# Weighing two of every four attention tiles in three float32r products, in a three-layer kernel

**Trace summary.** How to read it: one execution, slowest core, us unless ns; L and a number is a source line. 1 busy time by engine, 2 the same in 40 slices (tenths; PEclk the granted TensorE clock), 3 DMA queues, 4 the chain that set the end, 5 groups by cost and what they waited for, 6 DMA issues and landing times. The chain is left out here.

```text
span 2589.3 us, 32444 instructions
## 1 busy us (share of the span) xinstructions
PE 2373.7 (92%) x9556; PEld 1287.8 (50%) x9556; DVE 1771.7 (68%) x2206; ACT 1238.4 (48%) x1615; POOL 1544.7 (60%) x906
## 2 busy tenths in 40 slices
PE   7589999999999999999999958999999999976674
PEld 5334444444444444444444325767767676753454
DVE  7675766676667666766676335888888888879213
ACT  3213333434443333334434427877777777746320
POOL 0016666666666666666666735888888888874000
PEclk9869999999999999999999979999999999988895
DMA  6712222122212221222222211111111111103479
GB/s 193 200 45 67 67 81 72 60 75 81 78 53 76 82 79 53 81 78 81 59 68 63 68 55 28 36 28 36 36 38 35 30 36 36 28 23 131 146 252 265
DMA packets 174388, 200.71 MB, mean 78 GB/s; under 512 B 23432, under 2 KB 108240, under 8 KB 172560
## 3 DMA queue, kind: packets, MB, share of 16 engines
q1 hardware_dynamic: 150080, 178.76, 24.0%
q10 hardware_dynamic: 24208, 20.72, 2.5%
HBM read 159.18 MB, written 40.11 MB: 77 GB/s over the span
## 5 line engine op out<-in xcount | busy, mean ns | idle before, releaser
L490 PE MATMUL att<-probs,hv_tiles 128*128 128x512 f32 x2048 | 1019.6, 619 | 0.0
L577 ACT ACTIVATE probs<-scores 128x1024 f32<-128x1024 f32 x512 | 524.5, 1024 | 863.9 <-PE scores L485 863.9
L611 DVE TENSOR_REDUCE part_max<-side 128x1 f32<-128x1024 f32 x494 | 604.0, 1223 | 418.7 <-PE side L467 418.7
L603 POOL TENSOR_TENSOR sums<-sums,pair_sum 128x1024 f32<-128x1024 f32 x128 | 301.6, 2357 | 442.4 <-DVE pair_sum L629 442.4
L600 POOL TENSOR_TENSOR sums<-sums,probs 128x1024 f32<-128x1024 f32 x224 | 528.0, 2357 | 21.9 <-ACT probs L577 0.5
L490 PEld LDWEIGHTS att<-probs,hv_tiles 128*128 128x128 f32 x2048 | 347.6, 189 | 373.3 <-issue 372.5
L992 POOL TENSOR_TENSOR ve_low<-v_sb,ve_high 128x1024 fp32r<-128x1024 f32 x128 | 307.6, 2404 | 76.3 <-ACT ve_high L936 76.3
L1071 DVE TENSOR_REDUCE t_all<-parts 128x128 f32<-128x1152 f32 x128 | 288.6, 2255 | 3.3
L485 PEld LDWEIGHTS scores<-g_cols,f_tiles 50*128 50x128 f32 x1024 | 95.6, 183 | 390.9 <-issue 367.0
L485 PE MATMUL scores<-g_cols,f_tiles 50*128 50x512 f32 x1024 | 258.4, 501 | 2.1 <-DVE part_max L611 1.4
L987 POOL TENSOR_TENSOR v_sb<-v_sb,e_tok 128x1024 f32<-128x1024 f32 x128 | 241.7, 1899 | 17.0 <-ACT v_sb L931 10.2
(11 more groups left out here) (162 smaller groups left out, 2982.3 us busy)
## 6 DMA issues: line engine op xcount, KB each, us to landing
hv_tiles<-hv_scratch SPq DMA_DIRECT2D x128, 256.0 KB
w_sb<-in_L_ffn_weight SPq DMA_DIRECT2D x32, 1024.0 KB, 8.0
f_tiles<-f_scratch SPq DMA_DIRECT2D x256, 100.0 KB
f_all<-f_scratch SPq DMA_DIRECT2D x32, 384.0 KB, 6.4
xin<-in_x SPq DMA_DIRECT2D x32, 256.0 KB, 3.3
hv_scratch<-hv ACTq DMA_DIRECT2D x32, 256.0 KB, 3.4
x_res<-in_x SPq DMA_DIRECT2D x16, 512.0 KB, 4.6
y_scratch<-y_out SPq DMA_DIRECT2D x16, 512.0 KB, 5.1
```

The source lines that it names most:

```text
L490: done = nc.tensor.matmul(att[i][:, BANKS[h]], hv_tiles[slot][:, s * P:(s + 1) * P], probs[s][:, BANKS[h]], start=first, stop=final)
L577: nc.scalar.activation(probs[s][:], scores[:], ACT.Exp).then_inc(exped, 1)
L603: nc.gpsimd.tensor_tensor(sums[i][:], sums[i][:], pair_sum[:], ALU.add).then_inc(summed, 1)
L611: nc.vector.tensor_reduce(part_max[at // SET][:, at % SET, c:c + 1], source[:], AX.X, ALU.max).then_inc(side_free, 1)
```

**Timings so far.**

| What | Value |
|---|---|
| Time, median of 3 (lowest to highest) | 2592.7 us (2589.77 to 2593.1) |
| Profiled execution, its own time | 2590.98 us |
| Its span | 2589.3 us |
| 700 to 1300 us, inside the pair stage: TensorE busy | 600.00 us of 600, granted clock 1.00 |
| the same: VectorE, ScalarE, GpSimd busy | 412.00, 239.56, 382.35 us |
| Weighing, float32 128x512 (L490) | 2048 records, 1019.6 us busy |
| Exponential (L577) | 512, mean 1024 ns |
| Maximum of a side product (L611) | 494, mean 1223 ns |
| Pair sum (L629) | 128, mean 1212 ns |
| Reciprocal, a piece of the normalisation (L635) | 128, mean 940 ns |
| GpSimd sum (L600, L603) | 224 and 128, mean 2357 ns |

**Computes.**

```python
f = jnp.einsum('bnc,cd->bnd', xf, Wq)
g = jnp.einsum('bnc,cd->bnd', xf, Wk)
hv = jnp.einsum('bnc,ce->bne', xf, Wv)
scores = jnp.einsum('bnd,bmd->bnm', f, g)
beta = jax.nn.softmax(scores, axis=1)
att = jnp.einsum('bnc,bnm->bcm', hv, beta)
...
return gamma * att + x
```

**Change tried.** Of each group's four tiles, numbers 0 and 2 are weighed in another way. ScalarE rounds the tile of `probs` to float32r (`p_high`), VectorE takes the remainder (`p_low`). The same is done once a group for the two tiles' columns of `hv`, by ScalarE and GpSimd. TensorE then adds high x high, high x low and low x high, two banks each, six float32r products. Tiles 1 and 3 stay in float32. A split tile is weighed one step later than before, so that steps with split and float32 weighing alternate. In the last stage the token buffers go from 8 to 4.

```diff
+    SPLITS = (0, 2)
...
+        hv_high = [sb(f"hv_high{i}", [P, 2, P], F32R) for i in range(2)]
+        hv_low = [sb(f"hv_low{i}", [P, 2, P], F32R) for i in range(2)]
+        p_high = [sb(f"p_high{i}", [P, M], F32R) for i in range(2)]
+        p_low = [sb(f"p_low{i}", [P, M], F32R) for i in range(2)]
...
+        def split_columns(slot):
+            return hv_tiles[slot][:].rearrange("p (j u c) -> p j u c", u=2, c=P)[:, :, 0, :]
...
+            def weigh_split(g, j, slot, i, final=False):
+                pe.wait_ge(hv_split, g + 1)
+                pe.wait_ge(p_split, 2 * g + j + 1)
+                products = ((hv_high, p_high), (hv_high, p_low), (hv_low, p_high))
+                for at, (left, right) in enumerate(products):
+                    for h in range(2):
+                        done = nc.tensor.matmul(att[i][:, BANKS[h]], left[slot][:, j, :], right[j][:, BANKS[h]],
+                                                start=False, stop=final and at == len(products) - 1)
+                done.then_inc(weighed, 1)
...
                         def before(h):
-                            if s > 0:
-                                if gi == 0 and s == 1 and h == 0 and has_passed(k, 2):
+                            if s == 2:
+                                if gi == 0 and h == 0 and has_passed(k, 2):
                                     pe.wait_ge(y_ready, k - 1)
-                                weigh(s - 1, slot, i, h, first=gi == 0 and s == 1)
-                            elif gi > 0:
-                                weigh(GROUP - 1, 1 - slot, i, h)
-                            elif has_passed(k, 1):
-                                weigh(GROUP - 1, 1, 1 - i, h, final=True)
+                                weigh(1, slot, i, h, first=gi == 0)
+                            elif s == 3:
+                                if h == 0:
+                                    weigh_split(g, 0, slot, i)
+                            elif s == 0:
+                                if gi > 0:
+                                    weigh(GROUP - 1, 1 - slot, i, h)
+                                elif has_passed(k, 1):
+                                    weigh(GROUP - 1, 1, 1 - i, h)
+                            elif h == 0:
+                                if gi > 0:
+                                    weigh_split(g - 1, 1, 1 - slot, i)
+                                elif has_passed(k, 1):
+                                    weigh_split(g - 1, 1, 1, 1 - i, final=True)
...
                         nc.scalar.activation(probs[s][:], scores[:], ACT.Exp).then_inc(exped, 1)
+                        if s == 0:
+                            act.wait_ge(tiles_loaded[gi % 2], 3 * DMA * (k * FILLS + gi // 2 + 1))
+                            if has_passed(k, 1) or gi >= 2:
+                                act.wait_ge(weighed, (g - 1) * GROUP)
+                            nc.scalar.copy(hv_high[gi % 2][:], split_columns(gi % 2)).then_inc(hv_rounded, 1)
+                        if s in SPLITS:
+                            act.wait_ge(exped, t + 1)
+                            if has_passed(k, 1) or gi > 0:
+                                act.wait_ge(weighed, g * GROUP - 2 + s)
+                            nc.scalar.copy(p_high[s // 2][:], probs[s][:]).then_inc(p_rounded, 1)
...
+                    pool.wait_ge(hv_rounded, g + 1)
+                    nc.gpsimd.tensor_tensor(hv_low[gi % 2][:], split_columns(gi % 2), plain(hv_high[gi % 2][:]),
+                                            ALU.subtract).then_inc(hv_split, 1)
...
+            def split_probs(g, j):
+
+                dve.wait_ge(p_rounded, 2 * g + j + 1)
+                nc.vector.tensor_tensor(p_low[j][:], probs[SPLITS[j]][:], plain(p_high[j][:]), ALU.subtract).then_inc(p_split, 1)
...
                         if has_side(k, gi):
                             reach_max(side, g + LEAD, (gi + 1) % GROUPS, s)
+                        if s - 1 in SPLITS:
+                            split_probs(g, s // 2)
...
-    SLOTS = 8
+    SLOTS = 4
```

More of the change, by code:

```diff
@@ L341, in pairs @@
         paired, summed = p.sem("paired"), p.sem("summed")
+        hv_rounded, hv_split = p.sem("hv_rounded"), p.sem("hv_split")
+        p_rounded, p_split = p.sem("p_rounded"), p.sem("p_split")
         side_full, side_free = p.sem("side_full"), p.sem("side_free")
@@ L553, in _ @@
             for h in range(2):
-                weigh(GROUP - 1, 1, 1, h, final=True)
+                weigh(GROUP - 1, 1, 1, h)
+            weigh_split(BLOCKS * GROUPS - 1, 1, 1, 1, final=True)
             pe.wait_ge(total_copied, 2 * (BLOCKS - 1))
@@ L570, in run @@
                         if has_passed(k, 1) or gi > 0:
-                            act.wait_ge(weighed, t - GROUP + 1)
+                            if s not in SPLITS:
+                                act.wait_ge(weighed, t - GROUP)
                             if s < 2:
```

**Forecast.** VectorE was taken to bound the middle groups of the pair stage, TensorE the others. Gains of 38 us in 14 inner blocks and 15 us in the first and last blocks, about 54 us, gave 2540 us, range 2495 to 2595.

**Effect.** The kernel after takes 2798.2 us (median of 4 runs, 2795.39 to 2805.55), against 2592.7 us before: 1.08 times as long, 95% interval 1.0778 to 1.0822. That is 205.5 us more, where 52.7 us less was predicted.

What follows compares the result with a forecast made beforehand.

Steps and rivals of the forecast that it cites:

- TensorE would save 0.4 us a tile, some 115 us: Pair stage: six float32r products take 1.5 us against 1.91; 0.9 us less in each of 128 groups, if TensorE alone bound.
- VectorE's subtraction holds the engine 1.14 us, like the pair sum: Pair stage: each of two added 128x1024 subtractions a group holds VectorE 1.14 us before its next instruction starts.
- The way to the other side: Pair stage: TensorE waits 1 us more in 84 middle groups, about 2622 us; slower by over 0.2% had chance 0.16.
- The middle groups, with normalisation, keep 10.3 us, the others follow TensorE at 9.4: Inner blocks: VectorE holds six middle groups at 10.3 us; first and last gain 0.95 us each, without normalisation.
- The 8.0 us of VectorE's work: Pair stage, each group: four maxima, one pair sum and two subtractions on VectorE together take 8.0 us.
- 0.85 us of slack a block: Inner blocks: some 0.85 us of slack, added to 2 x 0.95 us, makes a gain of 2.75 us a block.
- ScalarE had the time for its share: The change's added work on ScalarE fits into its time; no size was given.
- GpSimd had the time as well: The change's added work on GpSimd fits into its time; no size was given.

**Why the prediction was wrong.**

The main cause is a lock between VectorE and GpSimd. The change gives VectorE two subtractions a group that read two operands from SBUF, while GpSimd adds `probs` from SBUF; whichever starts second stands still until the other is done. The subtraction took 1.67 us instead of 1.21, GpSimd's addition 2.88 instead of 2.36, and TensorE, which had no gap before, waited 136.0 us for VectorE's maxima of the `side` products. With a one-operand instruction of the same size in its place the kernel took 2659.8 us instead of 2798.2, and with GpSimd's additions cut to 16 columns 2658.7: about 138 of the 205.5 us.

By runs, the loss splits into three. The lock with what follows from it is 138.4 us (2798.2 to 2659.8). The length of VectorE's added instructions is 80.4 us (2659.8 to 2579.4, when the one-operand instruction is cut to 16 columns). What is left of the change gains 14.5 us against the kernel before of the same chip (2593.9). 138.4 + 80.4 - 14.5 is 204.3 us. The split holds for this order of taking things away: with VectorE's instruction already cut to 16 columns, its second operand costs 38.2 us (2617.6 to 2579.4).

So the lock is not the only fault. Without it the kernel still takes 2659.8 us, 120 above the forecast of 2540 and above its range. Against the kernel before, the pair stage is then 63.8 us longer: 48.2 us in the groups inside the 13 inner blocks, 19.0 us at the 14 borders of blocks, and 3.4 us less in the rest.

Point by point:

- **TensorE would save 0.4 us a tile, some 115 us.** Right in kind, too large. A step with a split tile (one weighed in six float32r products) takes 2.25 us against 2.58, a saving of 0.33; over 256 tiles that is 84 us. The six products with their edges take 1.59 us, not 1.5 (702.26 to the next scores at 703.85, kernel after).
- **VectorE's subtraction holds the engine 1.14 us, like the pair sum.** This is the step that failed, and it cost the 138.4 us. The pair sum is measured where GpSimd waits for it, so its row cannot show what a like instruction costs beside a busy GpSimd. The sum had no term for it, and the same lock stretched GpSimd's additions.
- **The way to the other side, that subtractions beside a busier GpSimd cost 1 us more in 84 groups, 2622 us.** It named the right pair of engines and too small a size: groups in which VectorE normalises nothing lost as well (11.18 us against 10.17 without the lock), and it took the clock as unchanged.
- **The middle groups, with normalisation, keep 10.3 us, the others follow TensorE at 9.4.** This step failed too. Without the lock they took mostly 10.67 and 10.17 us. The 8.0 us of VectorE's work in a group without normalisation would fit into TensorE's time, but not in the order in which it comes. In the kernel with one operand (VectorE, timeline):

```profile
218.75 1.23 DVE L655 TENSOR_REDUCE part_max<-side 128x1 f32<-128x1024 f32 x1 [1.34 <-PE side L477]
219.89 1.21 DVE L678 TENSOR_REDUCE p_low<-probs 128x1024 fp32r<-128x1024 f32 x1
221.02 1.22 DVE L673 TENSOR_TENSOR pair_sum<-probs 128x1024 f32<-128x1024 f32 x1
222.15 1.22 DVE L655 TENSOR_REDUCE part_max<-side 128x1 f32<-128x1024 f32 x1
224.09 1.23 DVE L655 TENSOR_REDUCE part_max<-side 128x1 f32<-128x1024 f32 x1 [0.72 <-PE side L477]
```

  Maximum, the instruction for the split tile, pair sum and maximum run back to back, and then the side buffer makes VectorE wait 0.72 us: from 218.75 to 224.09 are 5.34 us for two steps that TensorE does in 2.25 + 2.58 = 4.83. Elsewhere in the group VectorE idles 1.34 us. A sum of busy times does not see this. No run gave `side` a second buffer, so that the buffer sets this is read from the timeline and not tested.
- **The clock was taken as 1.00.** It was 0.95 in the stage, and fell after waits of TensorE of 1.1 to 2.1 us; the groups with a lower clock are 38.7 us longer in the inner blocks, longer waits included. With one operand it is 0.99, so most of it follows from the lock. The Trainium skill, on the page "TensorE: Matmul & The Clock Gate", in the section "What's actually happening", says that the default state is throttled and that activity releases it; the groups at 0.78 and 1.00 (13.12 and 11.55 us) fit this.
- **Not foreseen: the loads.** The sum counted on 0.85 us of slack a block, for which no row stands; instead the group across a border, 13.41 us before, took 14.7 in the median with the one-operand instruction. A split tile is weighed one step later, the queue's next tile load waits for it, and the shifts of a block (the maxima that its scores are made with) stand behind that load. With VectorE's added work nearly gone TensorE's scores still waited 18.2 us for `hv_tiles` and 19.3 us for the shifts. Sending the shifts first took their wait away and brought the border to 13.8 us and the time from 2659.8 to 2651.8; that the waits for `hv_tiles` have the same cause is read from the code and not tested.
- **Right:** ScalarE had the time for its share: it was busy for 828.67 of the 1540 us from 180 to 1720, though VectorE waited 25.2 us in all for its rounded tiles. GpSimd had the time as well (1077.70 us busy), but not at the right moments. The fewer token buffers, for which the sum had no term, cost 0.8 us.

**What to carry to other kernels.**

Before giving VectorE an instruction with two SBUF operands, look at what GpSimd does in the same stretch; a row in which GpSimd waits for that very instruction says nothing of its price beside it. Where two engines hand one buffer back and forth, add up the longest run of instructions between two uses of it, not only the busy time of the whole round. A wait moved by one step moves every load that stands behind it in the queue.

**What was unexpected of the hardware.**

- A VectorE subtraction of 128x16, with two SBUF operands, took 0.17 us alone and up to 2.42 us when it met GpSimd's addition of 128x1024; the full 128x1024 subtraction took between 1.21 and 3.42 us.
- A reduce over rows of one element, with one SBUF operand, 128x1024 in and out, takes 1.21 us, as long as the two-operand subtraction alone, and runs beside GpSimd's additions with hardly a trace on either: they took 2379 ns, 2357 before the change.
- Gaps of 1.1 to 2.1 us in TensorE's work, nearly all before `side`, stood before each fall of its clock in the pair stage; the granted clock of a group went to 0.77 at the lowest. Of 91 such gaps, 50 had no fall behind them.
